# An eight-core gated-convolution kernel on Trainium2: one packed parameter load, another order of the gate work, and another split of the output work among the engines

## The edit

- All parameters are packed on the host in one array. ScalarE's queue loads it in two DMAs, and the selectors in a third; SyncE's queue keeps chunk loads, stacks and stores.
- Between batch 0's statistics and its first output, TensorE does the gate work with no folding matmuls of batch 1 in between, and `rstd` is spread early, into another bank.
- `dcomp` rows of the two blocks stand apart: an output matmul contracts 64 rows (0 to 63 for block 0, 64 to 127 for block 1) in place of 128. The two matmuls that spread s use 49 rows each, starting at rows 0 and 64. The parts are stacked by six DMAs in place of three.
- GpSimd makes the comparison of the second piece of every chunk, in both batches, by a compare into a bfloat16 mask and a multiply. It no longer adds pairs of rows: TensorE folds all of batch 1's chunks from the ring (8 matmuls a chunk).
- ScalarE copies both pieces of a chunk at once and adds the mean to a whole chunk at once, but for the first and last chunk. `dcomp` holds three chunks in place of three pieces.
- Batch 1's statistics are taken by chunk 10 of batch 0, not by chunk 11, and its gate work is spread over chunks 10 to 14.

```diff
-            for i in range(IN_FLIGHT):
-                load(0, i)
-                if i == 1:
-                    sp.dma_start(con[:, :], consts).then_inc(consts_loaded, 16)
-            load_weights()
-            for i in range(IN_FLIGHT, CH):
-                load(0, i)
+            for g in range(RING):
+                load(g)
+            stack(0)
...
+            act.dma_start(fold_w, par_in[:, FOLD:FOLD + C]).then_inc(fold_loaded, 16)
+            act.wait_ge(half_set, 1)
+            nc.scalar.activation(warm, half_neg[:, 0:1], ACT.Sigmoid)
+            act.dma_start(par[:, GROUP_C:NPAR], par_in[:, GROUP_C:NPAR]).then_inc(par_loaded, 16)
+            act.dma_start(sel[:, :, :], selectors).then_inc(sel_loaded, 16)
...
+            def compress(g):                                    # GpSimd
+                d = dcomp[:, g % COPIES, PIECES - 1, :]
+                pool.wait_ge(copied, copies(g, PIECES - 1))
+                if g:
+                    pool.wait_ge(compared_p, g)
+                nc.gpsimd.tensor_scalar(maskb[:, :], d, thr, None, ALU.is_gt).then_inc(masked, 1)
+                pool.wait_ge(masked, g + 1)
+                nc.gpsimd.tensor_tensor(d, d, maskb[:, :], ALU.mult).then_inc(compared_p, 1)
...
+            def copy_s(g):                                      # ScalarE
...
+                    act.wait_ge(s_done, PIECES * (g + 1))
+                    nc.scalar.activation(dcomp[:, g % COPIES], ps_s[:, :, :], ACT.Copy).then_inc(copied, 1)
...
+            def add_mean(g):
...
+                if 0 < g < END:
+                    act.wait_ge(scaled, PIECES * (g + 1))
+                    nc.scalar.activation(chunk(g), chunk(g), ACT.Identity, bias=bias).then_inc(out_ready, 1)
...
+            def fold(g):                                        # TensorE
+                b, i = divmod(g, CH)
+                wait_loaded(pe, g)
+                for k in range(BLOCKS):
+                    for r in range(ROWS):
+                        side = r % SIDES
+                        last = nc.tensor.matmul(sums[b][side * C:(side + 1) * C], fold_w,
+                                                ring[:, g % RING, k, r], start=(i + k == 0 and r < SIDES),
+                                                stop=(i == LAST and k == BLOCKS - 1 and r >= ROWS - SIDES))
+                last.then_inc(folded, 1)
...
+            def spread_s(g):
...
+                for n in range(PIECES):
+                    if g and n == 0:
+                        pe.wait_ge(copied, copies(g - 1, PIECES - 1))
+                    lo = n * TILE_K
+                    nc.tensor.matmul(ps_s[:, n], sel[lo:lo + SK + 1, i // DEEP], stacked[lo:lo + SK + 1, b, i % DEEP],
+                                     start=True, stop=True).then_inc(s_done, 1)
...
+            def gain(g, n):
...
                 for k in range(BLOCKS):
-                    last = nc.tensor.matmul(ps_w[:, n, k], wout[:, b, k].rearrange("p c h -> p (c h)"),
-                                            dcomp[:, q % DEPTH, :], start=True, stop=True)
+                    rows = slice(k * TILE_K, (k + 1) * TILE_K)
+                    last = nc.tensor.matmul(ps_w[:, n, k], wout[rows, b], dcomp[rows, g % COPIES, n], start=True, stop=True)
...
+            for g in range(B * CH):                             # TensorE, the output loop
+                if g + 2 < B * CH and g + 2 != CH:
+                    spread_s(g + 2)
+                if g == CH:
+                    pe.wait_ge(wout_done, 2 * WOUT)
+                gain(g, 0)
...
+                gain(g, 1)
...
+                while folds < CH and folds < FOLD_FIRST + (13 * (g + 1) + TURN) // (TURN + 1):
+                    fold(CH + folds)
+                    folds += 1
```

More of the change, by code:

```diff
@@ L64 @@
 SIDES = P // C
[L67 to L73, removed]
+TILE_K = P // BLOCKS
+PARTS = 3
+DEEP = 4
+SROWS = CH // DEEP
+SK = PARTS * QUARTERS * SROWS
+COPIES = 3
+FOLD = 0
+GROUP_C = FOLD + C
+GROUP_F = GROUP_C + P
+THR = GROUP_F + P
+ONE = THR + 1
+W1H = ONE + 1
+W1F = W1H + HALVES * OC
+W2 = W1F + OC
+WBASE = W2 + C
+B1 = WBASE + P
@@ L75, in shape_constants, with packed @@
+B2 = B1 + 1
+WF = B2 + 1
+NPAR = WF + 1
+FIRST_UNITS = 6
+UNITS = [3, 3, 2, 2, 2, 2, 2, 2, 2, 2, 4]
+TURN = len(UNITS) - 1
+FOLD_FIRST = 3
+assert FIRST_UNITS + sum(UNITS) == BLOCKS * CH
+def packed(w1, b1, w2, b2, wf, bf, wf2, bf2):
     p = np.arange(P)
[L76 to L80, removed]
@@ L84, in shape_constants @@
-    consts[:, NEG_THR] = -consts[:, THR]
-    consts[:, ONE] = (k == NTHR) / QUARTERS
-    return consts
+    par[:, THR] = np.where(k < NTHR, thresholds[np.minimum(k, NTHR - 1)], -3e38)
+    par[:, ONE] = (k == NTHR) / HALVES
+    w1t = np.transpose(w1)
+    for h in range(HALVES):
+        par[h:P:HALVES, W1H + h * OC:W1H + (h + 1) * OC] = w1t
+        for blk in range(BLOCKS):
+            row = (blk * HALVES + h) * KROWS
+            par[row:row + NTHR, WBASE + h:WBASE + P:HALVES] = np.transpose(wf2)
+            par[row + NTHR, WBASE + h:WBASE + P:HALVES] = bf2
@@ L89, in row_selectors @@
+    for side in range(SIDES):
+        par[side * C:(side + 1) * C, W1F:W1F + OC] = w1t
+    par[0:OC, W2:W2 + C] = np.transpose(w2)
+    par[0:OC, B1] = b1
+    par[0:C, B2] = b2
+    par[0:C, WF] = wf[0]
+    par[C, WF] = bf[0]
+    return par
 def row_selectors():
@@ L113, in build @@
         ring = sb("ring", [P, RING, BLOCKS, ROWS, F])
-        pair_sum = sb("pair_sum", [P, 2, BANK])
-        dcomp = sb("dcomp", [P, DEPTH, BANK])
+        dcomp = sb("dcomp", [P, COPIES, PIECES, BANK])
+        maskb = sb("maskb", [P, BANK], BF16)
         bn = sb("bn", [P, NROWS, 3])
         zin = sb("zin", [P, 2 * F])
+        gates = sb("gates", [P, F + T])
+        stacked = sb("stacked", [P, B, DEEP, PIECES * F], BF16)
+        sel = sb("sel", [P, SROWS, P], BF16)
+        par = sb("par", [P, NPAR])
+        wout = sb("wout", [P, B, P])
+        small = sb("small", [P, 3 + B * 10])
+        warm = small[:, 2 + B * 10:]
+        half_neg, mean_side = small[:, 0:2], small[:, 2:2 + B]
+        mean, var, rstd = (small[:, 2 + (1 + 2 * j) * B:2 + (3 + 2 * j) * B].rearrange("p (b l) -> p b l", b=B)
+                           for j in range(3))
+        stat = small[:, 2 + 7 * B:2 + 10 * B].rearrange("p (b m) -> p b m", b=B)
         hidden = zin[0:OC, 0:F + T]
         u = zin[0:C + 1, 0:T]
-        gates = sb("gates", [P, F + T])
         parts = [zin[:, 0:F].bitcast(BF16), zin[:, F:2 * F].bitcast(BF16), gates[:, F:F + T].bitcast(BF16)]
[L123 to L145, removed]
         ps_s = ps("ps_s", [P, PIECES, BANK])
@@ L181, in build @@
         whole_s = sem("whole_s")
-        part_done = [sem(f"part_done{n}") for n in range(PARTS)]
+        part_done = [sem(f"part_done{x}") for x in range(PARTS)]
         rest_done = sem("rest_done")
@@ L197, in build, with chunk, wait_loaded @@
         out_v = out.rearrange("b c (h k i r) f -> b (c h) k i (r f)", h=HALVES, k=BLOCKS, i=CH)
[L199 to L206, removed]
+        NORM = 5
+        WOUT = 2
+        END = B * CH - 1
+        def chunk(g):
+            return ring[:, g % RING].rearrange("p k r f -> p k (r f)")
         def cols(n):
             return slice(n * BANK, (n + 1) * BANK)
-        def wait_loaded(eng, b, i, blocks=range(BLOCKS)):
+        def wait_loaded(eng, g, blocks=range(BLOCKS)):
+            b, i = divmod(g, CH)
             if i == LAST:
@@ L216, in wait_loaded, with copies, readies @@
             else:
[L217 to L253, removed]
+                whole = b * LAST + i
+                eng.wait_ge(loaded[whole % IN_FLIGHT], 16 * (whole // IN_FLIGHT + 1))
+        def copies(g, n):
+            return n + 1 if g == 0 else g + 2
+        def readies(g, n, k=0):
+            return n + 1 if g == 0 else g + 2 if g < END else g + 2 + n + (n and k)
         block = ctx.enter_context(nc.Block())
@@ L353, in _, with stack @@
-            whole = B * CH - 3
+                whole = b * LAST + i
+                if whole >= IN_FLIGHT:
+                    sp.wait_ge(loaded[whole % IN_FLIGHT], 16 * (whole // IN_FLIGHT))
+                sp.dma_start(chunk(g), x_v[b, :, :, i]).then_inc(loaded[whole % IN_FLIGHT], 16)
+            def stack(b):
+                for x in range(PARTS):
+                    sp.wait_ge(part_done[x], b + 1)
+                    if x == 0:
+                        sp.wait_ge(ones_set, 1)
+                    for n in range(PIECES):
+                        row = n * TILE_K + x * QUARTERS * SROWS
+                        sp.dma_start(stacked[row:row + QUARTERS * SROWS, b].rearrange("m d f -> m (d f)"),
+                                     parts[x][n * TILE_K:(n + 1) * TILE_K, :]).then_inc(stack_done, 16)
@@ new lines, in store, with store_first @@
+            def store(g):
+                b, i = divmod(g, CH)
+                whole = g - 1
+                if whole >= IN_FLIGHT:
+                    sp.wait_ge(stored[whole % IN_FLIGHT], 16 * (whole // IN_FLIGHT))
```

(164 more changed lines are left out.)

456 lines of the change are left out of this document (116 added, 340 removed).

## The computation

```python
v = group_norm(x, groups=32)                   # mean and variance over 2 channels x 256 x 256
zt = se(mean(v, axis=2)); zf = se(mean(v, axis=3))   # se: 64 -> 16, relu, 16 -> 64, sigmoid
out = zf[:, :, :, None] * zt[:, :, None, :]
out = einsum('bctf,oc->botf', out, wf) + bf    # one value s(t, f) per batch
dcomp = where(out > THRESHOLDS[23], out, 0)    # 23 thresholded copies of s
out = einsum('bktf,ck->bctf', dcomp, wf2) + bf2
return x + out * v
```

## Where the time went without the edit

| | |
|---|---|
| median of three executions | 259.7 us |
| profiled execution: slowest core's span | 256.4 us (its cores 250.2 to 256.4 us) |
| VectorE busy | 213.1 us, 83% |
| TensorE matmuls busy | 199.4 us, 78% |
| ScalarE busy | 127.0 us, 50% |
| GpSimd busy | 61.6 us, 24% |
| DMA | 68.46 MB, mean 267 GB/s |

### Its profile

How to read it: one execution, slowest core, us unless ns; L and a number is a source line. 1 busy time by engine, 2 the same in 40 slices (tenths; PEclk the granted TensorE clock), 3 DMA queues, 4 the chain that set the end, 5 groups by cost and what they waited for, 6 DMA issues and landing times.

```text
span 256.4 us, 2287 instructions; the slowest of 8 cores (250.2 to 256.4 us)
## 1 busy us (share of the span) xinstructions
PE 199.4 (78%) x744; PEld 88.6 (35%) x744; DVE 213.1 (83%) x277; ACT 127.0 (50%) x171; POOL 61.6 (24%) x46
## 2 busy tenths in 40 slices
PE   0086765676459698878859788989989999999991
PEld 0053332343324243223213233444434444444440
DVE  6374567776636879999999999988989999999992
ACT  2000000000001138667656658856998888888873
POOL 0000000000000508977758698230210000000000
PEclk9999599979959869999997979999999999999998
DMA  6986999999992396669999989622776677676688
GB/s 137 273 275 167 303 303 331 318 336 340 285 341 98 119 343 257 248 189 295 291 360 267 367 277 368 247 113 93 263 293 273 259 286 283 241 295 273 245 319 311
DMA packets 20040, 68.46 MB, mean 267 GB/s; under 512 B 1883, under 2 KB 2779, under 8 KB 20028
## 3 DMA queue, kind: packets, MB, share of 16 engines
q1 hardware_dynamic: 20028, 68.31, 77.1%
HBM read 33.96 MB, written 33.55 MB: 263 GB/s over the span
## 4 chain that ended last, share of the span: by engine, by line
PE 32%; DMA 29%; DVE 21%; SPq 8%; ACT 3%; issue 3%; POOL 2%; POOLq 0%; ACTq 0%; DVEq 0%
PE ps_w L744 24%; DMA ring<-x 24%; DVE ring L597 9%; DVE bn L508 8%; DMA out<-ring 4%; PE ps_s L732 3%; PE ps_f L687 3%; DVE dcomp L581 3%; SPq L275 2%; ACT ring L453 1%; SPq L319 1%; DMA stacked<-gates 1%; POOL pair_sum L374 1%; SPq L318 1%; POOL pair_sum L377 1%
## 5 line engine op out<-in xcount | busy, mean ns | idle before, releaser
L744 PE MATMUL ps_w<-dcomp,wout 128*128 128x512 f32 x256 | 125.5, 615 | 5.4 <-DVE ring L597 4.7
L508 DVE BATCH_NORM_STATS2 bn<-ring 128x6 f32<-128x512 f32 x128 | 81.1, 688 | 23.3 <-DMA ring<-x 23.3
L453 ACT ACTIVATE ring<-ring,mean 128x1024 f32<-128x1024 f32 x63 | 72.1, 1148 | 30.5 <-DVE ring L597 30.5
L597 DVE SCALAR_TENSOR_TENSOR ring<-ring,mean,ps_w 128x1024 f32<-128x1024 f32 x63 | 80.1, 1273 | 3.1 <-PE ps_w L744 3.0
L744 PEld LDWEIGHTS ps_w<-dcomp,wout 128*128 128x128 f32 x256 | 49.1, 196 | 58.2 <-issue 54.8
L687 PE MATMUL ps_w<-ring,con 128*64 128x256 f32 x256 | 37.5, 451 | 29.7 <-DMA ring<-x 16.2
L581 DVE SCALAR_TENSOR_TENSOR dcomp<-dcomp,con 128x512 f32<-128x512 f32 x49 | 43.7, 896 | 1.2 <-ACT dcomp L436 1.2
L436 ACT ACTIVATE dcomp<-ps_s 128x512 f32<-128x512 f32 x64 | 37.1, 583 | 6.3 <-PE ps_s L732 6.3
L687 PEld LDWEIGHTS ps_w<-ring,con 128*64 128x64 f32 x256 | 20.6, 162 | 46.1 <-DMA ring<-x 20.5
L410 ACT ACTIVATE square<-bn 128x128 bf16<-128x128 f32 x2 | 0.7, 371 | 66.3 <-DVE bn L508 66.3
L374 POOL TENSOR_TENSOR pair_sum<-ring 128x1024 f32<-128x1024 f32 x11 | 25.9, 2352 | 19.5 <-DMA ring<-x 19.5
(11 more groups left out here) (50 smaller groups left out, 55.2 us busy)
## 6 DMA issues: line engine op xcount, KB each, us to landing
ring<-x SPq DMA_DIRECT2D x30, 1024.0 KB, 12.4
out<-ring SPq DMA_DIRECT2D x29, 1024.0 KB, 4.3
out<-ring SPq DMA_DIRECT2D x5, 512.0 KB, 3.2
ring<-x SPq DMA_DIRECT2D x4, 512.0 KB, 10.7
stacked<-zin SPq DMA_DIRECT2D x4, 128.0 KB, 3.1
out<-ring SPq DMA_DIRECT2D x2, 256.0 KB, 3.2
stacked<-gates SPq DMA_DIRECT2D x2, 128.0 KB, 3.1
sel<-selectors SPq DMA_DIRECT2D x1, 194.0 KB
```

The lines of the kernel that those rows point to most:

```text
L453: nc.scalar.activation(xs, xs, ACT.Identity, bias=mean[:, b, 0:1]).then_inc(out_ready, 1)
L508: last = nc.vector.bn_stats(bn[:, row:row + 2].rearrange("p r m -> p (r m)"), ring[:, slot(b, i), k, 2 * j:2 * j + 2].rearrange("p r f -> ...
L597: nc.vector.scalar_tensor_tensor(out=xs, in0=xs, scalar=mean[:, b, 0:1], in1=ps_w[:, n], op0=ALU.subtract, op1=ALU.mult).then_inc(scaled, 1)
L744: last = nc.tensor.matmul(ps_w[:, n, k], wout[:, b, k].rearrange("p c h -> p (c h)"), dcomp[:, q % DEPTH, :], start=True, stop=True)
```

## A guess before measuring

The prediction took batch 0's output to be bound by VectorE and batch 1's by TensorE. Load stage 4, gates 3, batch 0's output 3 and batch 1's output 7 made 17 us off 259.7, so 243 us, range 235 to 255.

## Measured

Run time went up by 3.4%.

The changed kernel takes 268.3 us (median of four executions, 266.4 to 269.9) where the kernel before takes 259.65 us in the same session: a ratio of 1.034, 95% interval 1.029 to 1.039. It is slower by 3.4%, and 25 us over the predicted 243 us. In some executions the cores of one die, or of both, show a lower granted clock and the time is longer; the ratios leave those executions out, the medians do not.

A forecast was written before the change was run, and what follows sets the result against it.

The forecast's parts named there:

- the sum's first two terms: Load stage and gate work up to batch 0's first output: 4 us and 3 us off.
- The load stage, 4 us: Wait for batch 0's last chunk, up to 73 us: parameters on ScalarE's queue take 4 us off, no more.
- The gates, 3 us: Gate work, 73.44 to 94.97 us: without batch 1's folding matmuls 3 us off, six stack DMAs given back.
- Batch 0's output, 3 us from a shorter comparison: Batch 0's output, bound by VectorE: shorter GpSimd instructions stretch its 1416 ns comparison less, 3 us off over 16 chunks.
- Batch 1's output, 7 us from the row split: Batch 1's output: overlapping 64-row matmuls cut TensorE's 3.83 us a chunk to about 2.2; ScalarE then decides, 7 us off.
- The way to the other side: Both outputs: 64-row matmuls don't overlap, batch 1 stays at 3.83 us a chunk, comparisons wait for GpSimd; 262 us.

## Looking back

### Why the prediction was wrong

The prediction was 243 us, faster; measured were 268.3 us, slower than the 259.65 us before by 3.4% (interval 2.9 to 3.9%). The main cause of the slowdown is the order of two pieces of work. Batch 0's parts of s go into `stacked` by DMAs queued behind the loads of all 24 ring slots: finished at 80.2 us, they landed at 90.0 us, with 8.2 us for the last of them (9.8 us in the kernel before when its parts were put behind the same loads), while in the kernel before, with only five chunks of batch 1 ahead of them, they took 3 us. And at the turn between the batches TensorE waits for batch 1's parts, which land at 194.7 us, before it does chunk 15's output matmuls, while VectorE idles 7.3 us in one piece. With the first put right the changed kernel's ratio to the one before fell from 1.034 to 1.011, with the second to 1.018, and with both to 0.9975 (0.993 to 1.002): the two account for all of the slowdown against the kernel before. The first order alone, put into the kernel before, made it 2.4% slower. The prediction spoke of neither: it weighed engines' work per chunk, and read no order of waits at the turns.

The two orders do not account for the whole miss. With both put right the kernel took 260.7 us, still 17 us over the 243. The traces show where the forecast gains went: with the parts laid down ahead of the last three loads the first scale came at 91.1 us, 3.9 us earlier than before and not the 7 of the sum's first two terms; batch 0's output gave none of its 3 us; and with chunk 15 put right the turn between the batches still took 7.1 us longer than before, as much as batch 1's output won. No run separates what makes that turn longer.

Step by step:

**The load stage, 4 us: wrong.** The prediction took the wait until 73.4 us for one for the last chunk of batch 0, and the parameters' issues until 18.93 us for its cause. Batch 0's statistics were complete at 67.3 us already; this line of the kernel before has the two sums of the statistics, first and last start:

```profile
L514 DVE TENSOR_REDUCE stat<-bn x2: 491/494/498, 67.3 to 167.8; 128x2 f32<-128x256 f32 x2
```

What the chain showed at 73.44 us was a folding matmul of batch 1, placed in the middle of batch 0's gate work and waiting 4.5 us for chunk 16; it writes `ps_f`, the bank of batch 1's sums, and not `ps_w`. In the changed kernel the statistics were complete at 65.5 us, 1.8 us earlier. Moving the parameters' issues alone to ScalarE's queue in the kernel before gave 1.2 us, with an interval from 1.0% faster to 0.1% slower: chunk 4's load has to wait for chunk 0 to land, at 14.3 us, whatever stands between. There the statistics were complete 2.6 us earlier, and the same folding matmul of batch 1 still held the gate work until 73.4 us.

**The gates, 3 us, with six stack DMAs in it: right up to the parts, and then lost.** From complete statistics to finished parts took 18.0 us before and 14.7 us after, because no folding matmuls stand in between: 3.3 us, though the map's last matmuls took 2.07 us at a lower granted clock where they had taken 1.14 us before. With the load stage the parts were 5.1 us ahead, of 7 forecast. The prediction took the six stack DMAs for something to give back within its 3 us, and this is the step that failed: it gave no price to the queue they stood in, and from finished parts to the first spread passed 9.9 us after, 3.1 us before. The first scale came at 96.0 us, 1.0 us later than before, and the DMA engines, with the ring full and nothing to store, moved 31 and 2 GB/s for two fortieths of the span, 6.6 us each. The Trainium skill, "DMA: Bandwidth & Descriptors", section "Two DMAs through the same engine are not ordered", says that within one queue of one DMA engine descriptors start in order. By that rule small transfers wait for the megabytes issued ahead of them, and the trace agrees: 8.2 us at the longest behind all the loads, 4.5 us at most when the loads of chunks 21 to 23 were issued after them. Two other kernels with all the loads in front show 6.9 and 10.8 us at the longest, so the size varies from kernel to kernel.

**Batch 0's output, 3 us from a shorter comparison: the comparison did get shorter, the bound was wrong.** VectorE's comparison fell from 1416 ns to 725 ns. GpSimd's instructions were shorter, as forecast, but it was also busy for only 22.7 us of 55 in place of 41.9; in batch 1's output, with the same short instructions and GpSimd busy 34.6 us of 45, the comparison took 944 ns. Which of the two counts was not separated. The 725 ns stand in this line from 105 to 165 us of the kernel after, below the one of TensorE's folds:

```profile
L555 PE MATMUL ps_f<-ring,par 128*64 128x256 f32 x148 | 22.3, 453 | 13.4 <-DMA ring<-x 13.4
...
L474 DVE SCALAR_TENSOR_TENSOR dcomp<-dcomp,par 128x512 f32<-128x512 f32 x9 | 6.5, 725 | 0.0
```

But from the first scale to batch 1's complete statistics passed 72.8 us before and 74.9 us after, with 23 of batch 0's 32 pieces scaled by then before and 22 after. The columns of the next two lines, from 105 to 160 us of the kernel before and of the kernel after, are the stretch, its length, busy us of TensorE, its weight loads, VectorE, ScalarE and GpSimd, the granted clock, DMA share and GB/s:

```profile
105.00:160.00 55.00, 43.97 (x119) 15.98 (x119) 54.86 (x65) 37.54 (x53) 41.91 (x27) 0.94 0.93 307
```

```profile
105.00:160.00 55.00, 38.80 (x220) 17.16 (x218) 47.17 (x62) 24.87 (x17) 22.71 (x17) 0.90 0.93 286
```

VectorE was full before, with 54.86 of 55 us, and so were nearly the DMA engines. Once VectorE needs less, the last eight chunks of batch 1 seem to set the pace: each waits for a store to free its slot, TensorE's folds wait 13.4 us for them, and the output matmuls stand behind the folds. VectorE then idled 8 us of 55. This is read from the traces; no run moved the folds.

**Batch 1's output, 7 us from the row split: right in size, with another engine as the bound.** Four output instructions went from 1.72 us to about 0.9 us, the chunks came every 3.4 us as forecast, VectorE had 1.3 us of idle time in 45, and from batch 1's first scale to the last the kernel took 50.4 us in place of 57.5, 7.1 us less. The prediction let ScalarE decide, with 3.4 us a chunk, and VectorE come level. Measured, ScalarE's whole-chunk addition and copy took 2.0 and 1.0 us and it had 9 us of idle time in 45; VectorE was the full engine. With the split alone undone in the changed kernel (all 128 rows in each output matmul) its ratio rose from 1.034 to 1.083, about 13 us, and batch 1's output took 61.0 us. That is 3.5 us more than in the kernel before, and with what was lost ahead of it the reason that the loss exceeds 7 us. The Trainium skill, "TensorE: Matmul & The Clock Gate", section "Part 3: Packing small matmuls — row/col tiling", says that matmuls in different row groups of the array run at the same time. By that the two 64-row halves should take the time of one, and the trace agrees: eight instructions in 1.88 us against 3.70 us with 128 rows.

**The turn between the batches: not in the sum at all.** From batch 1's complete statistics to its first scale passed 23.6 us before and 33.7 us after: 10 us more, which is more than all that batch 1's output gained. One more piece of batch 0's output falls into it, 10 in place of 9. Of the 10 us, 4.7 us lie between the statistics and the finished parts (14.8 before, 19.5 after), 1.2 us in the stack's landing (3.2, then 4.3), and 4.2 us between landing and first scale (5.6, then 9.8). The order of chunk 15 explains most of the last: putting its matmuls first took 3.0 us off the first scale and 3.9 us off the time. The first did not go away with it, and the turn still took 30.7 us, 7.1 us more than before; the timeline shows the gate steps set one to a chunk and two of them behind ScalarE's 2.0 us whole-chunk additions. Whether a finer spacing would recover it was not tried.

The clock has a share in this that the prediction did not have either. From 170 to 204 us TensorE was busy 32.2 us at a granted clock of 1.00 before, and 22.0 us at 0.74 after; on the eight cores the clock was 1.00 before and 0.70 to 0.75 after. The last matmuls of batch 1's map took 1.03 us before and 2.08 us after:

```profile
178.61 1.03 PE L715 MATMUL ps_h<-gates,zin 65*128 65x256 f32 x4
```

```profile
184.25 2.08 PE L587 MATMUL ps_h<-gates,zin 65*128 65x256 f32 x4 [2.32 <-DVE zin L452]
```

and the output matmuls of a chunk, 1.88 us at a clock of 1.00, took 3.2 to 3.8 us each of the three times that they stood in the rest of the turn. The clock does not explain the slowdown by itself: the kernel with both orders put right took the same time as the one before, at a clock, averaged over its eight cores, of 0.88 to 0.90 where the one before had 0.94 to 0.96. What the turn would cost at the full clock no run shows.

The way to the other side that the prediction named, 64-row matmuls that don't overlap and comparisons on GpSimd that hold the rest up, did not happen: the matmuls overlap, and in batch 1's output TensorE's weight loads waited 1.3 us of 45 for GpSimd. That the kernel came out slower at all, for which the prediction left a chance of 0.07, came another way.

### What to carry to other kernels

Where a chain at a turn is read, name the tensor and batch of the instruction that ends the wait: the wait that ended at 73.44 us belonged to batch 1's folds, and the load stage seemed to be worth what it was not. When more loads are queued ahead of a small transfer that everything waits for, price its landing by the bytes in front of it, 8.2 us here against 3, and not by its own size alone. In an engine's stream, work that needs nothing should stand ahead of work that waits for a DMA; after a rewrite each turn wants its own milestone table, since the 7 us won in batch 1's output, and more, were lost there. When an engine is given less to do, look at its granted clock where it then waits: here TensorE's fell from 1.00 to 0.74 at the turn.

### What the runs showed of the hardware that was not expected

- Two float32 matmuls of 64 rows on rows 0 to 63 and 64 to 127, each over 512 columns, took together what one of 128 rows takes: eight instructions in 1.88 us against 3.70 us.
- On GpSimd a compare of 128x512 float32 against a per-partition value, with a bfloat16 result, took 1601 ns, longer than the multiply of two tensors of that size, 1177 ns; neither bounded a loop here.
- VectorE's comparison took 725 ns beside GpSimd instructions of 1.2 and 1.6 us in batch 0's output (GpSimd busy 22.7 us of 55), where it had taken 1416 ns beside ones of 1.2, 1.5 and 2.4 us (41.9 us of 55).
- At the turn between the batches the granted clock of TensorE was 1.00 on all eight cores with the engine busy 32 to 33 us of 34, and 0.70 to 0.75 with it busy 20 to 23 us. Four matmul instructions of the same shape took 1.03 us in the first case and 2.08 us in the second.
